# Preparing the output weights ahead of the first projection in a one-block vision transformer

### What does this kernel compute?

```python
h = patches @ W + b + pos_emb                     # (64, 16, 768) -> (64, 16, 192)
h = concat([cls_token, h], 1)                     # 17 tokens an image
q, k, v = split(layernorm(h) @ w_qkv.T + b_qkv)   # 12 heads of 16
a = softmax(0.25 * q @ k.T + 1.0) @ v
h = h + a @ w_out.T + b_out
logits = layernorm(h) @ weights_in.T              # 21 nodes
# walk down the tree by the signs of the logits, gelu of those met, times weights_out
h = h + coeff(logits) @ weights_out
```

### What does the change do?

The load of the output and node weights (`wox`) becomes the first on the SyncE queue; the identity (`small`) and the output bias become the first two on the ScalarE queue. Four fillers remain at the start; behind them TensorE turns the output weights, takes the mean, runs two fillers, and multiplies (`fold_wout`), all ahead of the first projection. The copy of the turned weights moves from ScalarE to VectorE, which now does it, the subtraction of the mean and the copy of the product as its first work behind the memsets.

```diff
-WARM = 8
+WARM = 4
...
+            sp.dma_start(wox[0:C], w_out_in).then_inc(in_wox, 16)
             load_first(0)
             load_first(2)
             sp.dma_start(x_sb[:, 0, 0:3], x_in[0, :, 0:3]).then_inc(in_x[1], 16)
-            sp.dma_start(small[:], small_in).then_inc(in_small, 16)
-            sp.dma_start(wox[0:C], w_out_in).then_inc(in_wox, 16)
-            sp.dma_start(wox[C:C + 1, 1, 0:D], bvo[:, D:2 * D]).then_inc(in_wox, 16)
...
-            def copy_woT():
-                sc.wait_ge(pe_woT, 1)
-                sc.activation(woT[:], woTB[0:C, 0:2 * (D + 1)].rearrange("p (c e) -> p c e", c=2), ACT.Copy).then_inc(woT_copied, 1)
...
+            sc.dma_start(small[:], small_in).then_inc(in_small, 16)
+            sc.dma_start(wox[C:C + 1, 1, 0:D], bvo[:, D:2 * D]).then_inc(in_wox, 16)
             load_first(1)
             load_first(3)
...
             clear_values(1)
-            copy_woT()
             copy_hT(0)
...
+            def copy_woT():
+                dve.wait_ge(pe_woT, 1)
+                dve.tensor_copy(woT[:], woTB[0:C, 0:2 * (D + 1)].rearrange("p (c e) -> p c e", c=2)).then_inc(woT_copied, 1)
+
...
             dve.memset(idle[:], 0.0).then_inc(idle_set, 1)
+            dve.memset(meanw[:], 1.0 / D).then_inc(consts_set, 1)
...
-            dve.memset(meanw[:], 1.0 / D).then_inc(consts_set, 1)
             dve.wait_ge(consts_set, CONSTS)
+            copy_woT()
+            center_weights()
+            copy_w2()
             position_bias()
             add_pos(0)
...
             head_masks()
-            center_weights()
             add_pos(2)
...
             scale_own_logits(3)
-            copy_w2()
             normalise(0, 0)
...
             def project_patches(s):
                 pe.wait_ge(in_x[s], 16)
                 if s == 2:
-                    pe.wait_ge(woT_copied, 1)
+                    pe.wait_ge(w2_copied, 1)
...
             def fold_wout():
                 pe.wait_ge(woT_copied, 1)
                 pe.wait_ge(winc_ready, 1)
-                pe.wait_ge(qk_copied, ST)
...
             pe.wait_ge(idle_set, 1)
             idle_matmuls(WARM)
+            turn_wout()
+            mean_win()
+            idle_matmuls(2)
+            fold_wout()
             project_first()
             project_second()
-            turn_wout()
-            mean_win()
             turn_hn(0)
             turn_cls()
...
             values(3)
-            fold_wout()
             turn_probs(1, 0)
```

### What does the profiler show before the change?

One profiled execution on the slowest core, in us unless ns is written; L12 is line 12 of the kernel. 1 busy time (PEld: TensorE's weight loads), 2 busy tenths in 40 slices (PEclk: granted clock), 3 DMA queues, 4 the chain that ended last, 5 costly groups with the idle time before them and its releaser, 6 DMA issues.

```text
span 78.8 us, 2476 instructions
## 1 busy us (share of the span) xinstructions
PE 73.4 (93%) x1009; PEld 63.6 (81%) x1009; DVE 47.4 (60%) x142; ACT 36.2 (46%) x83; POOL 14.1 (18%) x46
## 2 busy tenths in 40 slices
PE   4997999999999999999999999999999999999900
PEld 4996999896989999889877899879987789586500
DVE  4700198923889061897678558786295976997020
ACT  0002999700006905807941963277767554217500
POOL 2000007040006104000000000000032840862060
PEclk9999999999999999999999999999999999999985
DMA  2899999940031440124440002035363000000664
GB/s 17 273 418 321 307 328 322 336 130 0 2 111 19 42 45 7 32 80 41 45 116 6 8 0 90 18 36 59 32 60 33 0 0 0 0 8 0 145 152 127
DMA packets 17614, 7.42 MB, mean 94 GB/s; under 512 B 14194, under 2 KB 16740, under 8 KB 17604
## 3 DMA queue, kind: packets, MB, share of 16 engines
q1 hardware_dynamic: 16116, 4.86, 28.7%
q10 hardware_dynamic: 1408, 2.26, 8.9%
q0 software_dynamic: 80, 0.15, 0.8%
HBM read 5.62 MB, written 1.65 MB: 92 GB/s over the span
## 4 chain that ended last, share of the span: by engine, by line
PE 85%; DMA 7%; POOL 1%; ACT 1%; POOLq 1%; SPq 0%; issue 0%
PE ps L831 14%; PE ps L765 10%; PE ps L895 9%; PE ps L825 8%; PE ps L915 8%; DMA first<-first_in 7%; PE ps L866 6%; PE ps L879 5%; PE ps L910 5%; PE ps L754 5%; PE ps L746 4%; PE ps L950 4%; PE ps L814 2%; PE ps L960 1%; PE ps L935 1%; PE ps L805 1%
## 5 line engine op out<-in xcount | busy, mean ns | idle before, releaser
L831 PE MATMUL ps<-hnT,wqk 96*128 96x256 f32 (+3 forms) x48 | 11.5, 383 | 0.0
L831 PEld LDWEIGHTS ps<-hnT,wqk 96*128 96x128 f32 (+1 forms) x48 | 8.8, 190 | 1.4 <-issue 0.3
L370 ACT ACTIVATE kdb<-ps,small 64x256 f32<-64x256 f32 x16 | 6.2, 465 | 7.8 <-PE ps L831 7.8
L765 PE MATMUL ps<-first,x_sb 128*128 128x192 f32 x48 | 8.2, 328 | 0.0
L291 POOL TENSOR_TENSOR rstd<-ve,mhalf 128x2 f32<-128x2 f32 (+1 forms) x4 | 3.0, 744 | 28.1 <-DVE ve L504 28.1
L765 PEld LDWEIGHTS ps<-first,x_sb 128*128 128x128 f32 x48 | 7.8, 197 | 0.1
L282 POOL TENSOR_TENSOR rstd<-ve,mhalf 128x2 f32<-128x2 f32 (+1 forms) x5 | 3.4, 682 | 24.0 <-DVE ve L504 24.0
L895 PE MATMUL ps<-vd,pT 102*32 102x102 f32 x256 | 7.3, 254 | 0.0
L915 PE MATMUL ps<-wox,oT 96*128 96x213 f32 (+1 forms) x32 | 6.8, 350 | 0.0
L397 ACT ACTIVATE oT<-ps 96x256 f32<-96x256 f32 x8 | 5.1, 641 | 3.6 <-PE ps L910 3.6
L392 ACT ACTIVATE pT<-ps 102x512 f32<-102x512 f32 x8 | 4.8, 597 | 4.1 <-PE ps L879 3.4
(11 more groups left out here) (118 smaller groups left out, 134.9 us busy)
## 6 DMA issues: line engine op xcount, KB each, us to landing
x_sb<-x_in ACTq DMA_DIRECT2D x1, 768.0 KB, 9.9
x_sb<-x_in SPq DMA_DIRECT2D x1, 768.0 KB, 12.0
v_scratch<-v_sb SPq DMA_DIRECT2D x4, 192.0 KB, 2.0
vd<-v_scratch SPq DMA_DIRECT2D x24, 32.0 KB, 2.8
out_patch<-fin SPq DMA_DIRECT2D x6, 96.0 KB, 2.3
first<-first_in SPq DMA_DIRECT2D x1, 448.0 KB, 5.3
first<-first_in ACTq DMA_DIRECT2D x1, 448.0 KB, 6.0
x_sb<-x_in SPq DMA_DIRECT2D x1, 384.0 KB, 7.4
```

Source lines behind the costliest of these rows:

```text
L370: sc.activation(patch_places(kdb[:, s, n]), by_image(qbB[64:P, 0:TOK]), ACT.Copy, scale=mask[0:64, n:n + 1])
L765: last = pe.matmul(embedB[s][:, t], patches[s][:, k, t:TOK:2], wtok[:, k], start=(k == 0), stop=(k == KC - 1))
L831: last = pe.matmul(dst[:, 0:n], wqk[0:C + c, c, col * P:(col + 1) * P], hnT[0:C + c, c, tokens(s):tokens(s) + n], start=(c == 0), stop=(c ...
```

### How long did it take before?

| what | before |
|---|---|
| time, median of 3 runs (lowest, highest) | 81.07 us (80.58, 81.35) |
| the profiled execution: its time, its span | 80.62 us, 78.8 us |
| granted TensorE clock, mean of the span | 0.984 |
| busy: TensorE, VectorE, ScalarE, GpSimd | 73.4, 47.4, 36.2, 14.1 us |
| first projection (24 passes of 192 columns) on the chain of waits | until 9.41 us |
| second projection (24 passes of 192 columns) | 4.1 us |
| `w_out_in`, `small_in` | 159.8 KB, 73.0 KB |

### What was expected?

Loads set the pace at the start, then TensorE's nearly gapless stream. Load delay 0.65 us, less 0.1 and 0.6 us gained, gave -0.05 us; with 0.2 us for the clock, 81.2 us was predicted, range 80.5 to 82.3.

### Faster or slower?

Slower: a run takes 5.1% more time than it did.

The changed kernel takes 86.00 us (median of 4 runs, 84.85 to 87.04) against 80.89 us before: 1.051 times the time, 95% interval 1.043 to 1.058. Ratios compare only the fast executions of each kernel, those within 1.5% of its fastest one (here 85.67 and 84.85 us), so a ratio differs from the quotient of two medians, which is 1.063 here. The profiled execution took 85.67 us with a span of 83.9 us, 5.1 us more than before.

What follows compares the result with a forecast made beforehand.

Steps and rivals of the forecast that it cites:

- no change as the likeliest case: Whole kernel: time within 1% of before, chance 0.50, against 0.17 for faster and 0.33 for slower by over 1%.
- the term for the loads: At the start: 0.238 MB ahead of `first` at 409 GB/s delays it about 0.58 us, the first projection's end about 0.65 us.
- the landing at 6.49 us: At the start, before the change: the last piece of `first` lands then and ends the first projection's wait.
- The estimate that the work on the output weights would let the first projection begin at 5.8 us: Ahead of the first projection: identity, transposes, copy of `woT` and product end at 5.8 us, just before `first` lands.
- The rival that the prediction named: First projection: six passes at the slow clock lose 1.1 us, giving 82.2 us; slower by over 1% had chance 0.33.
- The 0.2 us that the prediction added for the clock: Added to the sum of the terms for the risk of a slow TensorE clock: 0.2 us.
- The term of 0.1 us: Transposes and mean leaving TensorE's stream: of their 0.62 us only 0.1 us gained, as they filled a wait.
- The term for the product of the output and node weights: Near 47 us: taking the product out of TensorE's stream gains 0.6 us.

### Why was the prediction wrong?

The prediction was 81.2 us, within 80.5 to 82.3 us, with no change as the likeliest case. The time is 86.0 us. The main cause is the order of the loads: with the new load order alone, and every engine's work as before, the kernel took 86.52 us, 1.066 times the time before (1.061 to 1.072).

The step that failed is the term for the loads. The prediction divided the 0.238 MB moved ahead of `first` (the projection's weights and first patches, loaded in four pieces on two queues) by 409 GB/s and put `first` back by 0.58 us, with the first projection ending at 10.05 us in place of 9.41 us. It treated the two queues as one pipe and counted bytes, and it let no later load wait. The first projection ended at 15.34 us, and a later load, the patches of group 2, then set the start of the third projection. What the runs showed:

- The landing of a piece depends on its queue. With the load of the output and node weights (`wox`, 159.8 KB) alone moved ahead on the SyncE queue the time rose by 2.4% (1.8 to 3.0): the SyncE pieces of `first` came 1.1 and 1.9 us later and the ScalarE pieces no later than before. The projection needs both.
- On the ScalarE queue the bytes ahead did not set the price. Two bias rows of 768 bytes put ahead cost 3.1% (2.3 to 3.9), the identity and a bias row, 74 KB, 3.8% (2.9 to 4.6). The identity alone cost 0.5% (0.0 to 1.0), one row alone 1.0% (0.3 to 1.7).
- With loads ahead on the ScalarE queue alone, the SyncE queue ran ahead. With two rows there, the SyncE piece of 448 KB took 3.7 us from issue to landing in place of 5.3 us, and the ScalarE piece of the same size 8.6 us in place of 6.0 us. In the changed kernel, with `wox` ahead on the SyncE queue as well, both were slower: 7.4 and 10.3 us.
- The delay reached the loads behind. In the changed kernel the last large load on the ScalarE queue, the patches of group 2, landed at 19.94 us in place of 14.0 us, and the third projection began at 19.98 us in place of 14.63 us. This delay of 5.35 us, less 0.6 us of work taken out later, plus 0.3 us of a late wait, is the 5.1 us of the span.

Starting the ScalarE queue 0.9 us later, with the same loads as before, cost 1.0% (0.4 to 1.7). Why two loads in the queue cost three times that stays open; in both traces the 20 passes behind the wait were slow as well (5.20 and 5.16 us). The traces do show what was late. A load raises its semaphore in sixteen steps. For the second piece of `first` (224 KB on the ScalarE queue) they come from 3.77 to 4.53 us in the kernel before. With two rows ahead fourteen come from 4.82 to 5.49 us and the last two at 6.14 and 8.34 us; with the late start fifteen come by 5.89 us and the last at 7.19 us. So in these two one or two shares of sixteen held up the whole piece. In the changed kernel ten come by 6.61 us and the last six from 7.31 to 9.32 us. There the patches of group 2 were also late as a whole: their first step came at 17.32 us in place of 13.11 us, the last at 19.94 us in place of 14.00 us. These are times of one execution of each kernel.

The Trainium skill, "DMA: Bandwidth & Descriptors", section "Issuing engines are not separate DMA queues", says that transfers started by different engines run on the same 16 DMA engines and interleave. The trace with the two rows fits that: the SyncE piece gained 1.6 us where the ScalarE piece lost 2.6 us. The same page of the Trainium skill, section "Why a DMA increments its semaphore by 16 and not by 1", says that a transfer counts as landed only when every DMA engine that it uses has finished. The traces agree: TensorE waited until the sixteenth step, at 8.34 us with the two rows, and began its passes at 8.39 us. No trace names the engine of a late share, so which one it was, and why it was late, is not settled.

The prediction also read the landing at 6.49 us as that of the last piece of `first`. It was the third, the one that TensorE waited for; the fourth, on the ScalarE queue, landed at 7.17 us in the kernel before.

The estimate that the work on the output weights would let the first projection begin at 5.8 us was short: it began at 7.04 us. The transposes took 0.85 us in place of 0.51 us, and the product 1.38 us in place of 0.78 us, at the slow pace that TensorE still had. This did not set the time, however: the second piece of `first` came only at 9.32 us.

The rival that the prediction named, slow passes in the first projection for 1.1 us, did occur, and larger: 20 passes took 5.97 us, about 2.6 us more than at the pace of the second projection (24 in 4.06 us). But it did not set the time of the changed kernel, where TensorE was free for the third projection at 19.92 us and its patches landed at 19.94 us. With more fillers in the changed kernel, so that TensorE had no gap ahead of the first projection, the passes took 0.19 us each, TensorE then waited 1.71 us for the patches of group 2, and the ratio was 1.057 (1.054 to 1.061), no better than 1.051 (1.043 to 1.058) without them. With the new load order alone the patches landed at 19.5 us and the third projection began at 20.29 us, so there the slow passes behind the long wait could account for up to 0.8 us. The 0.2 us that the prediction added for the clock rested on no row.

The term of 0.1 us, for taking the transposes and the mean (0.62 us) out from between the second and the third projection, was too small. The prediction held that they had filled a wait for the normalised tile. That tile was late before because VectorE had stood waiting for the position table, as its timeline of the kernel before shows:

```profile
9.47 0.35 DVE L522 TENSOR_TENSOR posbias<-pos 64x192 f32<-64x192 f32 x1 [5.69 <-DMA pos<-posb]
9.83 0.35 DVE L523 TENSOR_TENSOR posbias<-pos 64x192 f32<-64x192 f32 x1
10.22 0.56 DVE L532 TENSOR_TENSOR hx<-ps,posbias 128x384 f32<-128x384 f32 x1
```

The first projection had ended at 9.41 us, and its sum with the table began only at 10.22 us. With the projection later, the table is ready in time (the sum begins at 15.45 us, right behind the last pass), and the stretch between the second and the third projection on TensorE's timeline shrinks from 1.30 us to 0.74 us. So nearly all of the 0.62 us, 0.56 us, came free. The term for the product of the output and node weights, 0.6 us, was right: the delay fell from 5.35 to 4.77 us where the product had stood.

### What carries over to other kernels?

Where the first loads feed the first matmuls from two queues, a load put ahead is not priced by its bytes over the joint bandwidth: look at the landing of each piece on its own queue, note what stands ahead of it and how late it starts, and look at how the other queue fares. Here even two rows of 768 bytes cost 3.1%, so small loads belong behind the pieces that the critical path waits for. Look at all sixteen steps of a load's semaphore too: one late share can hold up a piece of which the rest has long landed. And read a load's effect at the last large load of the queue as well as at the first: here the 5 us appeared at the patches of group 2.

### What did the runs show of the hardware?

The landing of the second piece of `first` rose much faster than its issue: with the identity ahead 0.43 us of lag cost 1.1 us, and with the identity and a row ahead 1.0 us of lag cost 4.3 us. With two rows ahead half of its sixteen shares had landed at 5.2 us and the last one at 8.3 us. In the changed kernel the joint rate of the queues fell as well, from 373 to 285 GB/s in the stretch from 3 to 8 us; why it did is not shown.

TensorE slowed after a gap. In the kernel with the new load order alone it had stood idle for 3.96 us before the second piece landed. Two stretches behind that gap (from and to in us, length, then busy time and instructions of TensorE, its weight loads, VectorE, ScalarE and GpSimd, then the granted clock, the DMA share and GB/s) are:

```profile
9.00:11.00 2.00, 1.89 (x6) 1.90 (x7) 0.00 (x0) 1.10 (x1) 0.00 (x0) 0.50 1.07 239
...
13.00:15.00 2.00, 2.00 (x10) 2.00 (x10) 0.71 (x2) 2.00 (x2) 0.00 (x0) 0.69 1.02 318
```

The clock is 0.50 from 9 to 11 us, the lower level of 1.2 GHz, and rises between 13 and 15 us (0.69 in the mean); the 20 passes took 6.03 us. In the changed kernel the 20 passes took 5.97 us, though the granted clock reads 1.00 from 9.4 to 15 us, so the pace had to be read from the passes' own times.
